# The attention values' fp16 cast, moved from GpSimd to ScalarE for heads 1 to 7

**Profiler page.** The page is one execution under the profiler, slowest core; times in us unless marked ns, Lnnn a source line. Parts: engine busy times, 40 slices in busy tenths (PEclk is TensorE's granted clock), DMA queues, the critical chain, the costliest instruction groups (busy, mean ns, idle before and its releaser), DMA issues.

```text
span 532.9 us, 8615 instructions; the slowest of 8 cores (528.4 to 532.9 us)
## 1 busy us (share of the span) xinstructions
PE 465.0 (87%) x3394; PEld 252.8 (47%) x3394; DVE 365.3 (69%) x537; ACT 308.4 (58%) x459; POOL 166.3 (31%) x123
## 2 busy tenths in 40 slices
PE   0799959599898989899898688689999999999996
PEld 0244444266555555555555477334444444444444
DVE  1598689988888978888888459996654444443224
ACT  2569668577777677777777675654433333333222
POOL 0000055241615243242515031034444444343212
PEclk9899979989999999999999899789999999999999
DMA  7999858912011110202020530001111111111111
GB/s 211 336 331 335 279 42 205 378 74 38 8 26 18 22 23 5 41 1 43 0 36 1 171 147 2 0 1 39 43 57 45 56 41 59 41 39 59 41 59 60
DMA packets 21880, 45.49 MB, mean 85 GB/s; under 512 B 8384, under 2 KB 10944, under 8 KB 20816
## 3 DMA queue, kind: packets, MB, share of 16 engines
q1 hardware_dynamic: 21840, 44.94, 28.3%
HBM read 34.93 MB, written 8.42 MB: 81 GB/s over the span
## 4 chain that ended last, share of the span: by engine, by line
PE 71%; DVE 17%; ACT 6%; issue 3%; DMA 2%; POOL 0%; SPq 0%; ACTq 0%; DVEq 0%
PE ps L768 31%; PE ps L580 6%; DVE area L1183 6%; PE ps L659 4%; PE ps L635 4%; PE ps L636 4%; PE ps L609 4%; DVE mxp L1166 3%; ACT area L888 3%; PE ps L532 3%; PE ps L537 3%; PE ps L640 2%; PE ps L661 2%; DMA xT<-x 2%; PE ps L742 2%
## 5 line engine op out<-in xcount | busy, mean ns | idle before, releaser
L768 PE MATMUL ps<-area,WH 128*128 128x512 f16 (+1 forms) x528 | 154.0, 375 | 0.0
L768 PE MATMUL ps<-area,WL 128*128 128x512 f16 (+1 forms) x264 | 98.9, 374 | 0.0
L966 POOL TENSOR_TENSOR area<-area 128x1024 f16<-128x1024 f32 x24 | 51.1, 2130 | 151.3 <-ACT area L888 151.2
L1166 DVE TENSOR_REDUCE mxp<-ps 128x1 f32<-128x512 f32 x128 | 82.4, 683 | 13.2 <-PE ps L612 12.4
L888 ACT ACTIVATE area<-area 128x1024 f16<-128x1024 f32 x64 | 67.8, 1060 | 34.2 <-PE ps L661 33.0
L878 ACT ACTIVATE area<-ps 128x512 f32<-128x512 f32 x128 | 71.0, 595 | 16.4 <-PE ps L640 10.5
L768 PEld LDWEIGHTS ps<-area,WH 128*128 128x128 f16 x528 | 51.9, 98 | 60.0 <-issue 1.4
L1183 DVE TENSOR_TENSOR area<-area 128x1024 f16<-128x1024 f32 x40 | 60.0, 1503 | 16.5 <-ACT area L888 15.7
L659 PE MATMUL ps<-area 128*128 128x129 f16 x512 | 59.1, 222 | 10.6 <-issue 6.2
L1017 POOL TENSOR_TENSOR yT<-xrT,xT 128x512 f32<-128x512 f32 (+1 forms) x32 | 40.0, 1250 | 82.1 <-DVE xrT L1328 82.1
L609 PE MATMUL ps<-area 112*128 112x512 f16 x128 | 48.7, 386 | 14.7 <-DVE mxp L1166 13.3
(11 more groups left out here) (159 smaller groups left out, 721.0 us busy)
## 6 DMA issues: line engine op xcount, KB each, us to landing
xT<-x SPq DMA_DIRECT2D x16, 1024.0 KB, 15.0
xT<-x_own SPq DMA_DIRECT2D x8, 1024.0 KB, 18.1
out<-yT SPq DMA_DIRECT2D x31, 256.0 KB, 2.4
xT<-W SPq DMA_DIRECT2D x2, 2048.0 KB, 19.5
WL<-w_qk SPq DMA_DIRECT2D x1, 1792.0 KB, 21.9
area<-bias_vectors SPq DMA_DIRECT2D x16, 96.0 KB, 3.6
area<-area SPq DMA_DIRECT2D x24, 64.0 KB, 2.1
area<-bias_vectors SPq DMA_DIRECT2D x16, 48.0 KB, 3.3
```

The costliest lines, as they stand in the source:

```text
L768: mm = pe.matmul(bank(n % 4)[:, 0:z - a], wp[:, k, e * P:(e + 1) * P], gp[s][:, k, a:z], start=(k == 0 and l == 0), stop=(k == TB - 1 and ...
L966: nc.gpsimd.tensor_tensor(Plo[j % 2], P32[j % 2], Phi[j % 2], ALU.subtract).then_inc(lo_pool, 1)
L1166: nc.vector.tensor_reduce(mxp[:, i, half:half + 1], MB, AX.X, ALU.max).then_inc(m_free, 1)
```

**Timings so far.**

- time, median of 2 runs: 546.0 us (545.74 to 546.26)
- the profiled execution's own time, its span: 534.75 us, 532.9 us
- spans of the cores: 528.4 to 532.9 us
- mean granted TensorE clock of the cores: 0.965 to 0.972
- busy: PE, DVE, ACT, POOL: 87%, 69%, 58%, 31%
- chain that ended last: PE 71%, DVE 17%, ACT 6%
- VectorE's rest of tile 4 on that chain, heads 1 to 6: 2.23, 2.21, 2.22, 2.22, 2.23, 2.21 us

**Reference program.**

```python
def _L0_conv_ref(x, w_in, w_qk, w_out, rel_bias):
    xi = jnp.einsum('bcft,hc->bhft', x, w_in)
    xr = xi.reshape(B, h * f, T)                     # h 8, f 64, T 1024
    v = xr.reshape(B, h, f, T).transpose(0, 1, 3, 2)
    qk = jnp.einsum('bct,dc->bdt', xr, w_qk)
    ...
    sim = jnp.einsum('bhnd,bhmd->bhnm', q, k)
    sim = (sim + bias) * scale
    attn = jax.nn.softmax(sim, axis=-1)
    out = jnp.einsum('bhnm,bhmd->bhnd', attn, v)
    out = out.transpose(0, 1, 3, 2)
    out = jnp.einsum('bhft,ch->bcft', out, w_out)
    return out

x = x + _L0_conv_ref(_gn(x), ...)
# second layer: a gate of sigmoid(x @ W.T + b), a threshold, added to x
x = x + _L1_conv_ref(_gn(x), ...)
```

**Patch.** Head 0's cast stays on GpSimd. The casts of heads 1 to 7 are made by ScalarE, behind the `Phi` of tile 2 of the head in front; GpSimd waits for the cast and subtracts as before.

```diff
@@ ScalarE
+            def v_head(h):
+
+                if h == 1:
+                    act.wait_ge(xn_dve, len(DVE_NORM))
+                    act.wait_ge(xn_pool, len(POOL_NORM))
+                    act.wait_ge(v_hi, 1)
+                else:
+                    act.wait_ge(pv_done, h * TB - TB)
+                nc.scalar.activation(V[h % 2][:, :, NF:2 * NF], of_head(h), ACT.Copy).then_inc(v_hi, 1)
+
...
                     nc.scalar.activation(Phi[j % 2], P32[j % 2], ACT.Copy).then_inc(hi_done, 1)
+                    if nxt is not None and j == 2:
+                        v_head(nxt)
                     if (cur, j) in W_HEADS:
                         w_head(W_HEADS[cur, j])
@@ GpSimd
             def v_parts(h):
                 s = h % 2
-                if h >= 2:
-                    pool.wait_ge(pv_done, h * TB - TB)
-                nc.gpsimd.tensor_copy(V[s][:, :, NF:2 * NF], of_head(h)).then_inc(v_hi, 1)
+                if h == 0:
+                    nc.gpsimd.tensor_copy(V[s][:, :, NF:2 * NF], of_head(h)).then_inc(v_hi, 1)
                 pool.wait_ge(v_hi, h + 1)
                 alone(pool)
                 nc.gpsimd.tensor_tensor(V[s][:, :, 0:NF], of_head(h), V[s][:, :, NF:2 * NF], ALU.subtract).then_inc(v_rdy, 1)
```

**Predicted.** TensorE was taken to set the attention stage's pace, stalling once or twice per head on VectorE. 6 x 0.92 less 0.4 is about 5.1 us, so 546.0 becomes 540.9 us, between 538.8 and 544.0 us.

**After the run.** Run time went down by 0.97%.

| | before | after |
|---|---|---|
| time, median | 546.27 us (10 runs) | 540.71 us (11 runs) |
| ratio, 95% interval | | 0.9903 (0.9887 to 0.9918) |
| the profiled execution's own time | 534.75 us | 539.99 us |
| mean granted TensorE clock of its cores | 0.965 to 0.972 | 0.911 to 0.921 |

The account below looks back on a forecast made before the run.

Parts of the forecast that it names:

- The main cause: Attention, rest of the fifth key tile: GpSimd's values' subtraction holds up VectorE's, 2.22 us instead of 1.23; the change ends this.
- The gain per head: Heads 1 to 6: TensorE's stall of 1.23 us shrinks by 0.85 to 1.0 us each, 5.1 to 6.0 us in all.
- The last head: The last head and the stage behind it: untouched by the change.
- The copy's length: ScalarE, behind the third tile's cast: the 512-element copy takes 0.55 to 0.7 us, nearly all hidden in 0.69 us idle.
- The loss of 0.4 us in head 0: Head 0: GpSimd's subtraction gave way before; moved earlier it makes VectorE wait, a loss of about 0.4 us.
- The rival that a copy of over 1 us would delay the exponentials: Fourth tile, seven heads: some 0.5 us delay, collision stays, about 549.5 us; no own chance, slower by over 2% 0.02.

**Why the prediction was right, and where it was off.**

The prediction was 540.9 us, 5.1 less than 546.0; 540.71 was measured, 5.6 less than 546.27. The kernel is faster because GpSimd's subtraction of the values no longer holds up VectorE's subtraction for key tile 4, which TensorE waits for behind a maximum read: 2.2 to 2.4 us before, 1.22 to 1.31 us after, in each of heads 1 to 6.

**The main cause held.** In the kernel before, GpSimd's subtraction of the values begins just before VectorE's subtraction for tile 4 (0.29 us before it in head 4 of the first trace). VectorE then takes 2.22 us instead of 1.23, and the maximum read for which TensorE waits comes as much later. The change takes GpSimd's cast of 1.10 us away, and GpSimd's subtraction is over when VectorE starts (heads 1 to 4) or 0.23 us after (heads 5 and 6). That this coincidence is the cause, and not GpSimd's load, is shown by a kernel that keeps all of GpSimd's work and only puts its subtraction of the values later, behind its work on tile 5: it took 540.4 us, against 546.3 before. GpSimd's subtraction costs time only when it begins first: with a ScalarE copy merely added, and GpSimd's chain so put off by some 0.4 us, VectorE came first by 0.11 us in the heads at full clock, GpSimd waited instead, those heads lasted 27.5 instead of 28.5 us, and the time fell to 543.6 us with no work removed. With a copy short enough to delay nothing (0.61 us) it stayed at 546.6 us. The Trainium skill's page "SBUF — State Buffer", section "Who interferes with whom", states that a VectorE instruction with two inputs in SBUF contends with a GpSimd instruction that reads SBUF, that such contention is an exclusive lock, and that the order of issue decides which of the two blocks. The traces agree in both orders, but for some 0.15 us: VectorE takes 2.2 to 2.4 us when second and 1.23 when first, GpSimd 2.40 when second and 1.42 when first, and the second ends some 0.15 us sooner than if it began only when the first ends.

**The gain per head, predicted as 0.85 to 1.0 us in six heads.** It was 0.97 to 1.02 us at a granted clock of 0.81 and 0.89 us at 1.00, and 0.46 us across the return of the clock. The six sum to 5.2 us, 0.3 less than 6 times 0.92. The forecast also took 0.4 us off for a loss in head 0 that did not come, so that its 5.1 us agrees with the 5.2 us in part by luck: two misses cancel. The last head, which it called untouched, differed by 1.1 us between the two traces at the same clock, by the length of a stretch at a granted clock near 0.50. That stretch varies from core to core within one execution (9.7 to 12.6 us in the kernel before), and how much of the 5.6 us it makes is not shown.

**The copy's length, estimated as 0.55 to 0.7 us, was mis-sized.** It took 1.13 us. The estimate scaled a cast of 1,024 adjacent elements (1.06 us) by the count; the values of one head lie 32 bytes apart. With 512 adjacent elements, of another buffer, a copy of the same size took 0.61 us. The same page of the Trainium skill, in its note on cachelines in the section "Door 1: The DMA port swizzle", states that SBUF has 16-byte lines and that "each access that crosses to a new line pays a penalty". With a step of two such lines each element is on a new one, and the traces agree with it, 1.14 against 0.61 us, though the buffer changed along with the step. The miss cost nothing that shows in the sum. The copy moved the fourth tile's cast by 0.4 us at full clock, GpSimd's subtraction ended 0.23 us past VectorE's start, and only 0.08 us were lost on VectorE's instruction. With the cast left out altogether and no copy made, the kernel took 540.6 us.

**The loss of 0.4 us in head 0 did not come.** It was expected because there VectorE's subtraction for tile 4 began first and GpSimd's waited, an order that the change would turn round. It rested on a trace at a granted clock of 0.93 in that stretch, where VectorE began 0.39 us ahead of GpSimd; its own rows give 0.3 us. At the clock that the timed executions mostly had (0.78 there) the order was the same, but VectorE began only 0.09 us ahead (115.38 and 115.47 us). In the changed kernel GpSimd's subtraction, 114.58 to 116.00 us, reached only 0.25 us past VectorE's start at 115.75. VectorE's subtraction for tile 4 went from 1.23 to 1.33 us, 0.1 us, and no time was lost from head 0 to head 1 beyond 0.02 us: the changed kernel stood 0.37 us behind at 106 us and 0.39 at 140.7.

**What the prediction did not notice.** It took a time of 546 us and a profile of 534.75 us as if they belonged to one condition of the chip. The profiled execution had heads 1 to 6 at a granted clock of 1.00; in the timed ones the core that ends last nearly always has a mean clock near 0.915, and in the traces of such cores heads 1 to 4 are at 0.81 and take 31.25 us instead of 28.5. The sum came out all the same, since GpSimd's and VectorE's own durations were the same at either clock: 1.42 us for GpSimd's subtraction, and VectorE's ended 1.07 to 1.09 us behind it, at 0.81 as at 1.00. The spans of the single cores say so too: over the timed executions, the median of those with a mean clock of 0.96 or more is 530.8 us before and 525.3 us after, of those near 0.915 it is 543.4 and 537.6 us. The prediction never asked whether the gain is alike at both clocks; that it is was luck. Had TensorE been the bound throughout at the lower clock, four of the six gains would have vanished. It is the bound only after the change, when it is busy for 29.9 of 30 us; in those heads little more can come from VectorE's waits.

The rival that a copy of over 1 us would delay the exponentials and make the kernel slower had its first condition fulfilled (1.13 us) and not its effect. In heads 1 to 4 ScalarE had 0.99 us of idle time there and delayed nothing; in heads 5 and 6 the delay of 0.4 us was not seen in the length of a head, 27.59 us against 27.50 us without any copy. The collision that it also needed was gone.

What stays open: the copy alone gave 2.8 us in the medians, of which the two heads at full clock explain 2.0; in the traces the stretch of head 7 at a granted clock near 0.50 was also 1.3 us shorter, and why its length varies is not shown. A second meeting of the same kind is left and untried: in head 5 of the changed kernel GpSimd's multiplication of the last head's output runs from 258.16 to 259.51 us, and VectorE's subtraction for tile 2, begun at 258.96, takes 1.63 instead of 1.23 us, on the chain that ended last.

**What to carry to other kernels.**

When an instruction takes longer in one place than elsewhere with the same shape, look at what the other engines do in that moment. Here some tenths of a microsecond in who began first, GpSimd or VectorE, decided which of the two waited, and moving the harmless one behind was worth as much as taking work away. Before costs are read from a profile, compare the granted clock of its stages with that of the timed runs. Price a copy from a row with the same distance between its elements, not by their count alone.

**What the runs showed of the hardware.**

- A VectorE subtraction of two SBUF inputs that begins 0.14 to 0.30 us behind a GpSimd subtraction ends 1.07 to 1.09 us after GpSimd's end (229.75 us start, 231.97 end, GpSimd's end 230.89), where it takes 1.23 us alone: nearly its whole length. In the other order GpSimd's subtraction takes 2.40 us instead of 1.42.
- VectorE's maximum reads from PSUM did not get longer beside GpSimd: three in a row took 1.99 us at 263.27 us, beside GpSimd subtractions of the changed kernel all the while, and 1.97 us at 260.52 us, where GpSimd stood still for most of them.
- A ScalarE copy of 128x512 fp32 elements to fp16 took 0.61 us from adjacent elements and 1.12 to 1.16 us from elements 32 bytes apart in another buffer.
- At the start of head 7 TensorE stood idle for over 3 us, waiting for the maximum row. The granted clock then fell from 1.00 to near 0.50 (1.2 GHz), between 307 and 309 us in the kernel before and between 304 and 306 us in the changed kernel.
